# x and the query weights on ScalarE's DMA queue, the bias rows on SyncE's

## The chip, the cores and the metric

The kernel runs on the 8 cores of one Trainium2 chip. Every core runs the same program on its own rows; none waits for another. The metric is the device time in microseconds of the slowest core, so an improvement counts only if the slowest core has it.

## The reference, cut to what matters

A batch of 4 sequences of 256 rows and 256 features goes through a gated cross-attention of 16 heads of 16 features, and then through two cross-attention layers of 16 heads of 128 features, with a layer norm ahead of each, and a feed-forward part of width 1024. All in float32.

```python
# gated attention: queries from x, keys and values from the normalised context
an = layer_norm(ctx) * gamma + beta
x = x + tanh(gate) * (softmax(mask((x @ Wq.T) heads @ (an @ Wk.T) heads)) @ (an @ Wv.T)) @ Wo.T
# two layers: queries from the normalised x, keys and values from the raw context
for l in (1, 2):
    kh = concat([ctx @ wk + bk, bias_k]); vh = concat([ctx @ wv + bv, bias_v])
    x = x + softmax(((ln(x) @ wq + bq) @ kh.T) / sqrt(128)) @ vh @ wo + bo
out = x + gelu(ln(x) @ w_fc1 + b_fc1) @ w_fc2 + b_fc2
```

## The kernel before

Each core takes 128 rows of x of one sequence, and the 256 context rows of that sequence. The work is cut into heads: the gated part does 8 pairs of heads, each layer 8 pairs. Products of large weights are made in three passes of a high and a low part (`three_passes`, L269 to L273): ScalarE makes the high part of a half of a weight tile (wkH, wvH, L741), GpSimd or VectorE subtracts it from the raw tile to get the low part (wkL, wvL, L1124 and L1023). Weight tiles come in quads of heads, 512 KB each, into two buffers; a load goes out when both parts of the tile before the last have been made.

The order of every engine is written out by hand, and each engine works through its list in order. What matters here is the first part of it.

SyncE issues the loads one after the other (L358 to L376). The first ten have no wait: the two halves of the context rows (c_rows), x, the gated query weights w0q, the first 27 columns of the small parameters (prm), the gated key weights w0k, the other columns, the mask, the gated value weights w0v, and key weights 0 in two halves (wk_raw). Then it waits for beta_done, and writes beta_rows, a small table that GpSimd has made of the bias rows, to the chip's memory in 8 copies. Value weights 0 and 1 (wv_raw) follow, and `load_beta(0)`, which reads the table back and may go only when the write has landed (d_rows_out). Behind it stand key weights 1, w0o and the second beta.

ScalarE begins with a load of the bias rows bv_s (L793), a table load and two square roots of the layer norm of the context (L798). GpSimd makes an identity, clears a tile, waits for bv_s, subtracts (beta_s, L1140), and then waits for the other columns to prepare the key biases (kb_d, L1143).

TensorE begins with seven products that nobody reads (keep_warm, L456), transposes the context rows (L466), does three more such products, transposes x (L471), two more, transposes the normalised context rows (L477), makes the gated query from w0q (L485) and the first gated keys from w0k (L497). Then come the gated values from w0v (L504), which are ahead of the first gated scores (L531) in its order. The scores need q0mL and k0L from VectorE (L962, L967).

ScalarE splits key weights 0 (wkH, L741) ahead of the first exponentials (L750), and value weights 0 behind them.

Of the kernel before, what the change touches and what calls it, by code (L numbers as in the profile page):

```python
# [137 lines left out]
def build_program(nc, x_rows, x_t, ctx_rows, ctx_t, mask_rows, cols, ident_in, w0q, w0k, w0v, w0o,  # L138
                  wv, wk, wq, wo, bv_rows, out_rows, w1, w2, out):
    with ExitStack() as ctx:  # L140
        def sb(name, shape, dt=F32, on=ctx):
            return on.enter_context(nc.sbuf_tensor(name, shape, dt))

        def sem(name):
            return ctx.enter_context(nc.semaphore(name))
# [8 lines left out]
        def ring_bank(item):  # L154
# [5 lines left out]
        x = sb("x", [P, HID])  # L160
# [19 lines left out]
        bv_s, beta_s = sb("bv_s", [QUADS, 2, QW]), sb("beta_s", [QUADS, QW])  # L180
# [20 lines left out]
        w0q_s, w0k_s, w0v_s = [sb(n, [P, KT, HID], F32, gated) for n in ("w0q_s", "w0k_s", "w0v_s")]  # L201
# [16 lines left out]
        d_w0q, d_first, d_prm, d_w0k, d_w0v, d_w0o = [  # L218
            sem("d_" + n) for n in ("w0q", "first", "prm", "w0k", "w0v", "w0o")]
        d_crows = [sem(f"d_crows{t}") for t in range(TT)]  # L220
        c_dev, c_rs = sem("c_dev"), sem("c_rs")
        d_mask, d_x, d_rows, d_w1, d_w2, d_out = [
            sem("d_" + n) for n in ("mask", "x", "rows", "w1", "w2", "out")]
# [3 lines left out]
        d_bv, d_rows_out, d_wk_first = sem("d_bv"), sem("d_rows_out"), sem("d_wk_first")  # L227
# [64 lines left out]
        def split_count(n, halves):  # L292

            return n // WSLOTS * 2 + halves
# [7 lines left out]
        def half(ap, h):  # L302
            return ap[:, h * 512:(h + 1) * 512]

        def flat(ap):
            return ap.rearrange("p a b -> p (a b)")
# [4 lines left out]
        @block.sync  # L311
        def _(sp):
            def load_wv(n):
                if n >= 2:
                    sp.wait_ge(wv_hi[(n - 2) % WSLOTS], split_count(n - 2, 2))
                    sp.wait_ge(wv_lo[(n - 2) % WSLOTS], split_count(n - 2, 2))
                sp.dma_start(wv_raw[:, n % 2, :], wv[n]).then_inc(d_wv[n % 2], 16)

            def load_wk(n):
                if n >= 2:  # L320
                    sp.wait_ge(wk_hi[(n - 2) % WSLOTS], split_count(n - 2, 2))
                    sp.wait_ge(wk_lo[(n - 2) % WSLOTS], split_count(n - 2, 2))
                sp.dma_start(wk_raw[:, n % 2, :], wk[n]).then_inc(d_wk[n % 2], 16)

            def load_beta(n):
                if n >= 2:
                    sp.wait_ge(v_add, TT * (n - 2) + TT)
                if n == 0:
                    sp.wait_ge(d_rows_out, 16)
                src = beta_rows[n]  # L330
                spread = bass.AP(tensor=src.tensor, offset=src.offset, ap=[[QW, COPIES], [0, P // COPIES], [1, QW]])
                sp.dma_start(beta[:, n % 2, :], spread).then_inc(d_beta[n % 2], 16)

            def load_wq(n):
                if n >= 2:
                    sp.wait_ge(q_mm, 2 * (n - 2) + 2)
                sp.dma_start(wq_raw[:, n % 2, :], wq[n]).then_inc(d_wq[n % 2], 16)

            def load_wo(n, h):
                if n >= 2:  # L340
                    sp.wait_ge(wo_hi, 2 * (n - 2) + h + 1)
                    sp.wait_ge(wo_lo, 2 * (n - 2) + h + 1)
                sp.dma_start(half(wo_raw[:, n % 2], h), half(wo[n], h)).then_inc(d_wo[n % 2][h], 16)


            def load_rows():
                sp.dma_start(flat(rows_b[:, :, :]), bass.AP(tensor=out_rows.tensor, offset=out_rows.offset,
                                                            ap=[[0, P], [1, (LAYERS + 1) * HID]])).then_inc(d_rows, 16)

            def load_w1():  # L350
                sp.wait_ge(x_add, 1)
                sp.dma_start(flat(w1_s[:, :, :]), w1).then_inc(d_w1, 16)

            def load_w2():
                sp.wait_ge(x_add, 1)
                sp.dma_start(flat(w2_s[:, :, :]), w2).then_inc(d_w2, 16)

            for t in range(TT):  # L358
                sp.dma_start(c_rows[:, t, :], ctx_rows[:, t * HID:(t + 1) * HID]).then_inc(d_crows[t], 16)
            sp.dma_start(x[:, :], x_rows).then_inc(d_x, 16)  # L360
            sp.dma_start(flat(w0q_s[:, :, :]), w0q).then_inc(d_w0q, 16)
            sp.dma_start(prm[:, 0:C_FIRST], cols[:, 0:C_FIRST]).then_inc(d_first, 16)
            sp.dma_start(flat(w0k_s[:, :, :]), w0k).then_inc(d_w0k, 16)
            sp.dma_start(prm[:, C_FIRST:C_END], cols[:, C_FIRST:C_END]).then_inc(d_prm, 16)
            sp.dma_start(mask8[:, :], mask_rows).then_inc(d_mask, 16)
            sp.dma_start(flat(w0v_s[:, :, :]), w0v).then_inc(d_w0v, 16)
            sp.dma_start(half(wk_raw[:, 0, :], 0), half(wk[0], 0)).then_inc(d_wk_first, 16)
            sp.dma_start(half(wk_raw[:, 0, :], 1), half(wk[0], 1)).then_inc(d_wk[0], 16)
            sp.wait_ge(beta_done, 1)
            sp.dma_start(beta_rows, beta_s[:, :].unsqueeze(1).to_broadcast([QUADS, COPIES, QW])).then_inc(d_rows_out, 16)  # L370
            load_wv(0)
            load_wv(1)
            load_beta(0)
            load_wk(1)
            sp.dma_start(flat(w0o_s[:, :, :]), w0o).then_inc(d_w0o, 16)
            load_beta(1)  # L376

            done_at = {item[:2]: step for step in sorted(POOL_LO) for item in POOL_LO[step]}
            later = [(max(2 * (n - 2) + h, n + h - 2), load_wo, n, h) for n in range(1, QUADS) for h in range(2)]
            for n in range(2, QUADS):  # L380
                later += [(done_at[V, n - 2], load_wv, n), (BETA_AT[n], load_beta, n),
                          (done_at[K, n - 2], load_wk, n), (2 * (n - 2) - 1, load_wq, n)]
            later += [(-8, load_wq, 0), (-6, load_wq, 1), (-5, load_wo, 0, 0), (-5, load_wo, 0, 1)]
            later += [(5, load_w2), (7, load_w1), (-4.5, load_rows)]
            for step, load, *quad in sorted(later, key=lambda entry: entry[0]):
                load(*quad)
            sp.wait_ge(f2_add, 1)
            sp.dma_start(out, res[:, :]).then_inc(d_out, 16)
            sp.wait_ge(d_out, 16)
# [320 lines left out]
        def _(act):  # L710
# [79 lines left out]
                        key_hi(item[1])  # L790


            act.dma_start(flat(bv_s[:, :, :]), bv_rows).then_inc(d_bv, 16)  # L793
            act.wait_ge(consts, 2)
            load_table(ACT.Sqrt, 0)
            for t in range(TT):
# [444 lines left out]
```

## Time and profile before

| | us |
|---|---|
| median of three runs | 152.08 |
| lowest and highest run | 151.6, 153.22 |
| the profiled execution | 149.91 |
| its span, slowest core | 148.1 |
| its span, fastest core | 146.1 |

| engine | busy us | share of the span |
|---|---|---|
| TensorE (matmul) | 141.6 | 96% |
| VectorE | 104.3 | 70% |
| ScalarE | 102.5 | 69% |
| GpSimd | 72.1 | 49% |

The profile is of core 3, one of the two cores of 148.1 us. The span is the time from the first to the last instruction of a core; what the time holds beyond it lies around the program. The busy shares are averages: nearly all of TensorE's idle time is in the first quarter. The DMA engines moved 23.69 MB, 160 GB/s over the span.

### The profile page before, as it was taken

To read this page: it belongs to the slowest core of one execution; us is meant where nothing else is said; L and a number is where in the kernel's file an instruction comes from. 1 tells how busy PE (TensorE), PEld (TensorE's weight loads), DVE (VectorE), ACT (ScalarE), POOL (GpSimd) and SP (SyncE) were. 2 spreads that over 40 slices of the span, in tenths; PEclk is the share of its full clock that TensorE was granted. 3 is DMA by queue.
4 is the path that set the end of the run, shared out by engine and by line. 5 is a ranking of instruction groups with operands and counts; after the bars stand their busy time and mean duration, and the time that the engine had idled before them with its cause. 6 is when DMAs were issued, how large, how long until landed. Compare 5 with 4: busy or idle time off the path is not lost.

```text
span 148.1 us, 3316 instructions; the slowest of 8 cores (146.1 to 148.1 us)
## 1 busy us (share of the span) xinstructions
PE 141.6 (96%) x1096; PEld 128.7 (87%) x1096; DVE 104.3 (70%) x329; ACT 102.5 (69%) x278; POOL 72.1 (49%) x78
## 2 busy tenths in 40 slices
PE   7998997989999999999999999999999999999992
PEld 7976975758678999999999998998999999979892
DVE  1577878658565598968778956558989999843471
ACT  4567968397877579879767845856889667636650
POOL 5213665479351059838797950005869965300000
PEclk9999999999999999999999999999999999999999
DMA  4796697947499178987928952005848200000001
GB/s 97 214 242 259 166 298 238 304 171 237 157 264 279 68 231 198 236 280 181 344 100 215 332 232 82 0 0 175 321 128 232 73 4 0 0 0 0 4 0 35
DMA packets 9113, 23.69 MB, mean 160 GB/s; under 512 B 1216, under 2 KB 1856, under 8 KB 8840
## 3 DMA queue, kind: packets, MB, share of 16 engines
q1 hardware_dynamic: 9080, 23.45, 52.5%
q8 instruction: 9, 0.15, 0.4%
q14 instruction: 8, 0.07, 0.1%
q10 hardware_dynamic: 16, 0.03, 0.1%
HBM read 23.21 MB, written 0.26 MB: 159 GB/s over the span
## 4 chain that ended last, share of the span: by engine, by line
PE 63%; DMA 13%; ACT 7%; DVE 6%; issue 5%; SPq 3%; POOL 2%; ACTq 0%; DVEq 0%
PE ring L442 8%; PE a_ps L610 8%; DMA wv_raw<-wv 8%; PE ring L271 7%; PE ring L273 7%; PE ring L272 7%; PE pt_ps L516 5%; DMA wk_raw<-wk 5%; ACT pr L750 5%; DVE pr L907 3%; PE o_ps L271 3%; PE o_ps L273 3%; PE o_ps L272 3%; PE ring L696 3%; PE sc L273 2%
## 5 line engine op out<-in xcount | busy, mean ns | idle before, releaser
L1132 POOL TENSOR_TENSOR woL<-wo_raw,woH 128x512 fp32r<-128x512 f32 x15 | 19.2, 1280 | 26.4 <-DVE woH L947 26.4
L1124 POOL TENSOR_TENSOR wvL<-wv_raw,wvH 128x512 fp32r<-128x512 f32 x16 | 21.0, 1321 | 12.8 <-ACT wvH L741 12.8
L1124 POOL TENSOR_TENSOR wkL<-wk_raw,wkH 128x512 fp32r<-128x512 f32 x15 | 19.6, 1326 | 7.4 <-ACT wkH L741 7.2
L907 DVE TENSOR_SCALAR_CACHE_REDUCE pr<-pr,rs 128x256 f32<-128x256 f32 x48 | 21.1, 478 | 0.8
L271 PE MATMUL ring<-ctxH,wkH 128*128 128x256 f32 x64 | 19.1, 298 | 0.0
L273 PE MATMUL ring<-ctxH,wkL 128*128 128x256 f32 x64 | 17.9, 279 | 0.0
L272 PE MATMUL ring<-ctxL,wkH 128*128 128x256 f32 x64 | 17.9, 279 | 0.0
L750 ACT ACTIVATE pr<-sc,nb 128x257 f32<-128x257 f32 x32 | 14.9, 477 | 4.1 <-DVE nb L900 3.9
L758 ACT ACTIVATE pt<-pt_ps 128x512 f32<-128x512 f32 x24 | 14.3, 594 | 4.7 <-PE pt_ps L516 4.5
L442 PE MATMUL ring<-hT,wq_raw 128*128 128x128 f32 x128 | 16.9, 275 | 0.0
L923 DVE SCALAR_TENSOR_TENSOR kL<-ring,kH 128x512 fp32r<-128x512 f32 x16 | 11.0, 690 | 7.5 <-ACT kH L765 7.5
L610 PE MATMUL a_ps<-pt,v 128*128 128x128 f32 x120 | 16.0, 276 | 0.0
L516 PE MATMUL pt_ps<-ident,pr 128*128 128x128 f32 x96 | 15.1, 280 | 0.9 <-DVE pr L907 0.7
L442 PEld LDWEIGHTS ring<-hT,wq_raw 128*128 128x128 f32 x128 | 15.7, 191 | 0.2
L785 ACT ACTIVATE aH<-a_ps,prm 128x128 fp32r<-128x128 f32 x30 | 9.4, 366 | 8.5 <-PE a_ps L610 8.5
L610 PEld LDWEIGHTS a_ps<-pt,v 128*128 128x128 f32 x120 | 14.7, 191 | 0.3 <-issue 0.2
L516 PEld LDWEIGHTS pt_ps<-ident,pr 128*128 128x128 f32 x96 | 10.5, 141 | 3.8 <-DVE pr L907 3.1
L271 PE MATMUL ring<-wvH,ctxH 128*128 128x512 f32 x32 | 13.8, 431 | 0.0
L940 DVE SCALAR_TENSOR_TENSOR aL<-a_ps,prm,aH 128x128 fp32r<-128x128 f32 x30 | 9.1, 345 | 6.0 <-ACT aH L785 5.9
L273 PE MATMUL ring<-wvH,ctxL 128*128 128x512 f32 x32 | 12.6, 395 | 0.0
L272 PE MATMUL ring<-wvL,ctxH 128*128 128x512 f32 x32 | 12.6, 395 | 0.0
L916 DVE TENSOR_TENSOR v<-ring,beta 128x512 f32<-128x512 f32 x16 | 10.9, 685 | 2.0 <-PE ring L273 2.0
(136 smaller groups left out, 377.9 us busy)
## 6 DMA issues: line engine op xcount, KB each, us to landing
wv_raw<-wv SPq DMA_DIRECT2D x8, 512.0 KB, 7.4
wq_raw<-wq SPq DMA_DIRECT2D x8, 512.0 KB, 6.4
wo_raw<-wo SPq DMA_DIRECT2D x16, 256.0 KB, 5.2
wk_raw<-wk SPq DMA_DIRECT2D x7, 512.0 KB, 6.0
beta<-beta_rows SPq DMA_DIRECT2D x8, 256.0 KB
w_s<-w SPq DMA_DIRECT2D x2, 1024.0 KB, 8.0
wk_raw<-wk SPq DMA_DIRECT2D x2, 256.0 KB, 7.1
w0o_s<-w0o SPq DMA_DIRECT2D x1, 512.0 KB, 10.8
```

The source lines that it names most:

```text
L271: pe.matmul(dst, lhs[0], rhs[0], start=first, stop=False)
L272: pe.matmul(dst, lhs[0], rhs[1], start=False, stop=False)
L273: return pe.matmul(dst, lhs[1], rhs[0], start=False, stop=last)
L442: mm = pe.matmul(dst[:, h * P:(h + 1) * P], wq_raw[:, n % 2, c:c + HD], hT[:, kt, :], start=kt == 0, stop=kt == KT - 1)
L516: mm = pe.transpose(pt_ps[:, c:c + P], pr[:, s % 2, h, tt * P:(tt + 1) * P], ident[:, :])
L610: mm = pe.matmul(heads_bank(p, h), v[:, n % VSLOTS, tt, hh * HD:(hh + 1) * HD], pt[:, (G0 + p) % PT_SLOTS, (h * TT + tt) * P:(h * TT + tt ...
L750: e = act.activation(pr[:, s % 2, h, 0:width], src[:, h, 0:width], ACT.Exp, bias=nb[:, s % 2, h:h + 1], scale=scale, accum_out=sm[:, s % 2 ...
L758: act.activation(pt[:, s % PT_SLOTS, :], pt_ps[:, :], ACT.Copy).then_inc(pt_cp, 1)
L907: t = dve.tensor_scalar(pr[:, s % 2, h, 0:SEQ], pr[:, s % 2, h, 0:SEQ], rs[:, s % 2, h:h + 1], None, ALU.mult, ALU.add, accum_out=told[:, ...
L923: dve.scalar_tensor_tensor(kL[:, n % VSLOTS, hh:hh + 2, 0:SEQ], ring_bank((K, p))[:, :].rearrange("p (h t) -> p h t", h=2), SCALE, as_f32( ...
L1124: pool.tensor_tensor(half(flat(lo[:, n % WSLOTS]), h), half(raw[:, n % 2, :], h), as_f32(half(flat(hi[:, n % WSLOTS]), h)), ALU.subtract). ...
L1132: pool.tensor_tensor(half(flat(woL[:, n % 2]), h), half(wo_raw[:, n % 2], h), as_f32(half(flat(woH[:, n % 2]), h)), ALU.subtract).then_inc ...
```

## The change

The loads of x and w0q are issued by ScalarE, in place of the load of the bias rows, and the bias rows are loaded by SyncE behind w0k. SyncE's other loads keep their order. No wait is added or taken away, and no instruction of TensorE, VectorE or GpSimd moves.

```diff
             for t in range(TT):
                 sp.dma_start(c_rows[:, t, :], ctx_rows[:, t * HID:(t + 1) * HID]).then_inc(d_crows[t], 16)
-            sp.dma_start(x[:, :], x_rows).then_inc(d_x, 16)
-            sp.dma_start(flat(w0q_s[:, :, :]), w0q).then_inc(d_w0q, 16)
             sp.dma_start(prm[:, 0:C_FIRST], cols[:, 0:C_FIRST]).then_inc(d_first, 16)
             sp.dma_start(flat(w0k_s[:, :, :]), w0k).then_inc(d_w0k, 16)
+            sp.dma_start(flat(bv_s[:, :, :]), bv_rows).then_inc(d_bv, 16)
             sp.dma_start(prm[:, C_FIRST:C_END], cols[:, C_FIRST:C_END]).then_inc(d_prm, 16)
             sp.dma_start(mask8[:, :], mask_rows).then_inc(d_mask, 16)
             sp.dma_start(flat(w0v_s[:, :, :]), w0v).then_inc(d_w0v, 16)
...
-            act.dma_start(flat(bv_s[:, :, :]), bv_rows).then_inc(d_bv, 16)
+            act.dma_start(x[:, :], x_rows).then_inc(d_x, 16)
+            act.dma_start(flat(w0q_s[:, :, :]), w0q).then_inc(d_w0q, 16)
             act.wait_ge(consts, 2)
             load_table(ACT.Sqrt, 0)
```

SyncE's queue from its first load to the first read of beta, before; a row is a load with its tile, its source and its shape:

```order
L359 DMA c_rows<-ctx_rows 128x256 x2
L360 DMA x<-x_rows 128x256
L361 DMA w0q_s<-w0q 128x512
L362 DMA prm<-cols 128x27
L363 DMA w0k_s<-w0k 128x512
L364 DMA prm<-cols 128x128
L365 DMA mask<-mask_rows 128x256
L366 DMA w0v_s<-w0v 128x512
L367 DMA wk_raw<-wk 128x512
L370 DMA beta_rows<-beta_s 64x1x512 [waits beta_done]
L317 DMA wv_raw<-wv 128x1024 x2
L332 DMA beta<-beta_rows 128x1x512 [waits d_rows_out]
```

The same piece with the change:

```order
L359 DMA c_rows<-ctx_rows 128x256 x2
L360 DMA prm<-cols 128x27
L361 DMA w0k_s<-w0k 128x512
L362 DMA bv_s<-bv_rows 8x1024
L363 DMA prm<-cols 128x128
L364 DMA mask<-mask_rows 128x256
L365 DMA w0v_s<-w0v 128x512
L366 DMA wk_raw<-wk 128x512
L369 DMA beta_rows<-beta_s 64x1x512 [waits beta_done]
L317 DMA wv_raw<-wv 128x1024 x2
L332 DMA beta<-beta_rows 128x1x512 [waits d_rows_out]
```

Two loads are gone ahead of the first columns, one has come in ahead of the other columns; the second half of wk_raw follows the first in both and is left out. The wait for beta_done, which hangs on bv_s, stands where it stood.

ScalarE's start, before, where unread is the target of a small activation that brings a table in:

```order
L793 DMA bv_s<-bv_rows 8x1024
L724 ACT_TABLE_LOAD
L724 ACTIVATE unread<-eps 128x1 [waits consts]
L798 ACTIVATE ln_sd<-ln_mv,eps 128x1 [waits ln_agg] x2
L715 ACTIVATE anT<-ring,prm 128x256 [waits ln_tr,d_first]
```

And with the change:

```order
L792 DMA x<-x_rows 128x256
L793 DMA w0q_s<-w0q 128x512
L723 ACT_TABLE_LOAD
L723 ACTIVATE unread<-eps 128x1 [waits consts]
L798 ACTIVATE ln_sd<-ln_mv,eps 128x1 [waits ln_agg] x2
L714 ACTIVATE anT<-ring,prm 128x256 [waits ln_tr,d_first]
```

One issue more stands ahead of the first table load; nothing else moved on ScalarE.

## Rows read from the trace of the kernel before

**Rows 1.** Spans and granted clock of three cores.

```profile
core 0: 148.1 us, clock 0.981
...
core 3: 148.1 us, clock 1.000
...
core 5: 146.1 us, clock 1.000
```

**Rows 2.** Chain of waits, core 3: start us, us, what.

```profile
13.37 0.99 ACT pr L750 x4
...
17.92 11.62 DMA wv_raw<-wv
```

**Rows 3.** Timeline of TensorE, core 3: start us, us, instruction, idle before it.

```profile
4.21 1.06 PE L466 MATMUL o_ps<-ident,c_rows 128*128 128x128 f32 x4
5.06 1.49 PE L456 MATMUL sc<-zero 128*128 128x128 f32 x6
...
11.68 0.38 PE L531 MATMUL sc<-k0H,q0mH 32*128 32x256 f32 x2 [0.45 <-DVE k0L L967]
```

**Rows 4.** Timeline of SyncE's queue, core 3.

```profile
1.64 0.43 SPq L360 DMA_DIRECT2D x<-x_rows  x1
...
2.64 0.43 SPq L362 DMA_DIRECT2D prm<-cols  x1
...
5.94 0.82 SPq L370 DMA_DIRECT2D beta_rows<-beta_s  x1
6.82 2.73 SPq L317 DMA_DIRECT2D wv_raw<-wv  x2
13.38 0.62 SPq L332 DMA_DIRECT2D beta<-beta_rows  x1
```

**Rows 5.** DMA issues: count, KB each, us to landing; the last from 6.8:7.2.

```profile
c_rows<-ctx_rows SPq DMA_DIRECT2D x2, 128.0 KB, 2.6
...
x<-x_rows SPq DMA_DIRECT2D x1, 128.0 KB, 4.0
...
wv_raw<-wv SPq DMA_DIRECT2D x1, 512.0 KB, 7.8
```

**Rows 6.** Timeline of VectorE, core 3.

```profile
11.12 0.41 DVE L967 TENSOR_TENSOR k0L<-ring,k0H 128x256 fp32r<-128x256 f32 x1
...
13.15 0.08 DVE L982 DVE_READ_ACCUMULATOR2_ANT nb<- 128x1 f32 x1
```

**Rows 7.** Stretches, core 3: busy us by engine, then clock, DMA share, GB/s.

```profile
3.00:5.00 2.00, 2.00 (x11) 2.00 (x11) 1.45 (x6) 0.63 (x3) 1.27 (x1) 1.00 0.58 130
5.00:13.00 8.00, 7.34 (x48) 6.23 (x46) 4.70 (x15) 4.73 (x11) 0.97 (x4) 1.00 0.97 269
14.00:16.40 2.40, 2.40 (x17) 2.09 (x18) 2.37 (x11) 2.40 (x8) 1.12 (x2) 1.00 0.22 58
```

**Rows 8.** Waits of core 3, 0 to 35 us: total us, times, longest.

```profile
ACT wvH L741 <- DMA wv_raw<-wv: 2.3, 1, 2.3
...
PE o_ps L556 <- DMA w0o_s<-w0o: 0.8, 1, 0.8
```

**Rows 9.** Timeline of core 0: SyncE, VectorE and TensorE.

```profile
6.50 0.82 SPq L370 DMA_DIRECT2D beta_rows<-beta_s  x1
...
10.38 1.13 PE L504 MATMUL a_ps<-w0v_s,anT 128*128 128x256 f32 x4 [0.77 <-DMA w0v_s<-w0v]
...
10.79 0.41 DVE L967 TENSOR_TENSOR k0L<-ring,k0H 128x256 fp32r<-128x256 f32 x1
...
12.24 0.62 SPq L332 DMA_DIRECT2D beta<-beta_rows  x1
```

**Rows 10.** Timeline of GpSimd and ScalarE, core 3.

```profile
3.18 1.27 POOL L1140 TENSOR_TENSOR beta_s<-bv_s 8x512 f32<-8x512 f32 x1 [0.75 <-DMA bv_s<-bv_rows]
...
4.12 0.29 ACT L798 ACTIVATE ln_sd<-ln_mv,eps 128x1 f32<-128x1 f32 x1 [1.31 <-DVE ln_mv L994]
...
8.36 0.25 POOL L1143 TENSOR_TENSOR kb_d<-prm 128x32 f32<-128x32 f32 x1 [3.91 <-DMA prm<-cols]
```

## The prediction, made before the changed kernel ran

> **What bounds the kernel now.** I began with the page. The slowest cores span 148.1 us, the best 146.1, and two kinds of core are slow: core 3 at a granted clock of 1.000, core 0 at 0.981 [rows 1]. The execution took 149.91 us, so 1.8 us lie around the span; the median of the three runs is 152.08 us, 2.2 us above this execution. I work out a difference and take it off the median.
>
> Second, the chain of waits of core 3 [rows 2]. Its head is SyncE's list of issues and the landing of the first key weights, which ScalarE splits until 13.37 us; further on, at 17.92, stands an 11.62 us transfer of value weights 2. After 38 us it is nearly all TensorE. The change touches the first 10 us alone, so it pays only by what reaches TensorE through that head.
>
> Third, the timelines of the head, because a chain tells nothing of what is almost as late. x lands at 1.64 + 4.0 = 5.64 us [rows 4, 5]. But TensorE is busy with itself: the transposes of c_rows, and from 5.06 us three keep-warm products of about half a microsecond each, end near 6.4 us [rows 3], and only then come the transposes of x. From there to the end of the first gated keys at 9.9 us it has no wait at all. The first layer norm, the gated query and the gated keys are thus paced by TensorE's own order, not by x, w0q, w0k or the first columns. The first scores start at 11.68 us, after a wait of 0.45 us for VectorE's k0L, which ends at 11.12 + 0.41 = 11.53 [rows 3, 6]; VectorE works on TensorE's results until then and waits for no load.
>
> Fourth, the DMA engines [rows 7]: at 0.58 between 3 and 5 us, full between 5 and 13, at 0.22 between 14 and 16.4. The hole at 14 us has its cause in SyncE's queue: the load of beta may go only when beta_rows has landed, which is at 13.38 us [rows 4], and two loads of weights stand behind it. Core 3 pays for the hole: ScalarE waits 2.3 us for value weights 2, TensorE 0.8 us for w0o [rows 8].
>
> **The change, part by part.**
>
> *x and w0q leave SyncE.* The first columns, issued at 2.64 us, take x's slot at 1.64 [rows 4]: 1.0 us earlier, and w0k with them. One issue comes in behind (bv, about 0.47 us with its gap, as x's 0.43), so the other columns, the mask, w0v and both halves of key weights 0 start 0.5 us earlier. What x, w0q, the first columns and w0k gain is worth nothing: TensorE's own order hides it, as above. Were the keep-warm products gone, x would be the next to bind.
>
> *w0v.* On core 3 the scores wait for k0L anyway: 0. Core 0 waits 0.77 us for w0v before a block of 1.13 us whose last record overlaps the scores by 0.07, at 11.44; its k0L ends at 10.79 + 0.41 = 11.20 [rows 9]. At most 0.24 us.
>
> *Key weights 0.* ScalarE ends their split at 13.37 us; the maximum that its next step needs is there at 13.23 [rows 2, 6]. At most 0.14 us on core 3.
>
> *ScalarE.* It issues two loads instead of one: 0.47 us more ahead of its table load. Its first square root waits 1.31 us for VectorE [rows 10], so 0.84 us of cover are left. 0.
>
> *bv on SyncE, and what is queued behind it.* GpSimd could start on bv at 3.18 us [rows 10]. Now bv is issued at about 2.6. Its landing there is not shown. Lower bound: c_rows' 2.6 us in an empty queue, 5.2 us. Upper bound: GpSimd's next step waited until 8.36 us for the columns that stand behind bv in line [rows 10], 8.3 us. I take x's 4.0 us, the nearest row, since x stands behind 256 KB of c_rows as bv does behind 256 KB of w0k: 6.6 us. GpSimd subtracts for 1.27 us, so SyncE, which waits in order, issues beta_rows at 7.9 us (6.5 to 9.6) instead of 5.94: 2 us later (0.5 to 3.6). Value weights 0 and 1 go behind it (6.82 us becomes 8.8), then the wait for beta_rows' landing, beta, key weights 1, w0o. GpSimd's columns step, at 8.36 for its own load, stays behind beta's 7.9.
>
> Does the late issue reach the landings? This is where I choose. The engines are full from 5 to 13 us [rows 7] and must first move all up to key weights 0. Value weights 0 took 7.8 us from issue to landing [rows 5]; at 269 GB/s their 512 KB are 1.9 us, the rest is standing in line. Core 0 issues beta_rows 0.56 us later than core 3, yet has it landed 1.14 us earlier, 12.24 against 13.38 [rows 4, 9]: the line sets the landing, not the issue. And the line starts sooner: 2 us at 0.58 hold 0.84 us of idle engines. Bounds for beta_rows' landing: 0.84 us earlier, or, if its whole 7.4 us went with the issue, 2 us later (3.6 at the far bound). I take 0.4 us earlier, nearest to the 0.5 us by which the line is fed sooner.
>
> *Sum.* Core 3: up to 0.14 at key weights 0, and about 0.4 at w0o and value weights 2, where beta_rows' landing passes through one to one. Core 0, equally slow: 0.24 at w0v, and little behind. The slower of the two sets the time: 0.3 us less. That is 149.6 us for this execution and **151.8 us** for the median.
>
> **The rivals.**
>
> *Nothing moves (152.1 us).* The landings that come earlier are those with slack, and the full engines undo the rest. For it: the head paced by TensorE and VectorE. Against: the idle share at 3 to 5 us. The Trainium skill's page "DMA: Bandwidth & Descriptors", section "Issuing engines are not separate DMA queues", speaks for this one: loads issued from different engines run on the same 16 DMA engines, and a second issuer saves issue time alone. The trace agrees in so far as those engines read 0.97 from 5 to 13 us.
>
> *c_rows shares the engines (152.5 us).* If x and w0q take turns with c_rows, 256 to 384 KB more pass before its second half is in; at 269 GB/s that is 1.0 to 1.5 us, and it lands at 4.8 to 5.3 us instead of 1.19 + 2.6 = 3.8. TensorE wants it in the second half of its c_rows transposes, at 4.21 + 0.53 = 4.74 [rows 3]. So 0.1 to 0.5 us are lost on every core, 0.4 net at the upper end. Against: the first c_rows load is issued together with x, not after it. The same page, section "Queues, rings and completion order", has each DMA engine go round between its queues.
>
> *SyncE's wait decides (154.1 us).* The line runs dry before beta_rows arrives in it, and its landing goes with its issue: 2 us later. Beta, key weights 1 and w0o follow; core 3's waits for w0o and value weights 2 have no slack, so up to 2 us are paid. It decides from the moment at which beta_rows lands after 13.4 us, and reaches 1% at 14.9. For it: the hole at 14 us exists, and its length hangs on this one semaphore. Against: a line that is full until 13.
>
> *The hole closes (150.1 us).* Value weights 0 and 1, issued later, keep the engines busy while beta_rows lands earlier; core 3's two waits go and it ends as core 5 does, 2.0 us sooner [rows 1]. Against: core 0 is equally slow at a lower clock.
>
> **How the numbers follow.** Forecast 0.39, nothing 0.25, c_rows 0.12, SyncE's wait 0.12, the hole 0.12. The forecast's own range is 151.1 to 152.1. The wait's case spreads from 152.6 to 154.1 and beyond, so 0.10 of it is over 1%. The range, 150.0 to 153.4, leaves out the upper part of that case and little else. About 1% (1.5 us) is what a measurement of this kernel tells from no change, as its three runs spread from 151.6 to 153.22. Faster by over 1%: 0.14 (the hole, and a tail of the forecast); within 1%: 0.75; slower: 0.11.
>
> **What would show it.** Right: x's transposes still start when the keep-warm products end; the scores still start at k0L's end, near 11.6 us; SyncE issues beta_rows near 7.9; beta goes out at or before 13.4 on a core like 3. Wrong: beta_rows' landing follows its issue; the transposes of c_rows wait for their second half; ScalarE stands for value weights 0 at 14.6 us. I would be wrong in size if TensorE's pace in its keep-warm products changed, which nothing here prices.

## The result, and the profile after

The change made the kernel slower. Over 20 runs of each, the kernel before has a median of 149.85 us and the changed one 151.38 us; the ratio of undisturbed runs is 1.0139, with a 95% interval of 1.0105 to 1.0174, some 2 us. That ratio, like all those below, leaves out the runs of a kernel that are over 1.5% above its fastest, or in which one die (cores 0 to 3 or 4 to 7) is over 1% longer than the other at a lower clock. The forecast was 0.3 us less. The new median lies inside the stated range only because the kernel before, on more runs, is 2.2 us below the median of three from which the forecast was taken off.

The spans of the changed kernel, beside [rows 1]:

```profile
core 0: 148.2 us, clock 0.988
core 1: 149.2 us, clock 0.998
core 2: 147.7 us, clock 1.000
...
core 7: 150.1 us, clock 0.986
```

The mean of the eight spans went from 147.0 to 148.0 us. Core 2 is the clearest to read: it kept its full clock in both, its first scores start earlier than before (10.77 us against 11.79), and yet it took 1.4 us more (146.3 us before). SyncE's queue on core 2 of the changed kernel, as in [rows 4]; start, time to issue, what:

```profile
3.90 0.53 SPq L365 DMA_DIRECT2D w0v_s<-w0v  x1
4.47 0.43 SPq L366 DMA_DIRECT2D wk_raw<-wk  x1
4.94 0.44 SPq L367 DMA_DIRECT2D wk_raw<-wk  x1
8.72 0.81 SPq L369 DMA_DIRECT2D beta_rows<-beta_s  x1
9.57 2.38 SPq L317 DMA_DIRECT2D wv_raw<-wv  x2
13.18 0.62 SPq L332 DMA_DIRECT2D beta<-beta_rows  x1
```

From 5.38 to 8.72 us SyncE issues nothing: it waits for GpSimd's beta_s, which waits for bv. The waits of core 2 from 0 to 35 us say so (total, times, longest):

```profile
POOL beta_s L1140 <- DMA bv_s<-bv_rows: 5.0, 1, 5.0
ACT wvH L740 <- DMA wv_raw<-wv: 3.9, 2, 2.2
```

The DMA engines run out of work in that time. Core 1 of the changed kernel, columns as in [rows 7]; the last two numbers are the DMA share and the GB/s:

```profile
10.00:11.00 1.00, 1.00 (x8) 0.90 (x7) 0.84 (x2) 0.95 (x4) 0.01 (x1) 1.00 0.06 18
11.00:12.00 1.00, 1.00 (x5) 0.54 (x3) 0.93 (x4) 0.83 (x3) 0.25 (x1) 1.00 0.78 88
```

The same core before, where value weights 0 and 1 had been in line since 7 us:

```profile
10.00:11.00 1.00, 0.20 (x3) 0.16 (x4) 0.73 (x3) 0.63 (x2) 0.00 (x0) 1.00 1.13 260
```

Over the eight cores the share between 10 and 11 us is 0.94 to 1.18 before and 0.06 to 0.80 after. The bytes fell on every core, also where the share stayed near 0.8: 260 to 365 GB/s before, 18 to 154 after. How this reaches TensorE is on core 2's ScalarE, changed kernel; the bracket is the idle time before the instruction and what ended it:

```profile
15.40 1.15 ACT L740 ACTIVATE wvH<-wv_raw 128x512 fp32r<-128x512 f32 x2 [1.68 <-DMA wv_raw<-wv]
16.46 0.49 ACT L749 ACTIVATE pr<-s,nb 128x256 f32<-128x256 f32 x1
```

ScalarE's order is fixed: the split of value weights 0 stands ahead of the next softmax piece, pr, which needs no weights. VectorE scales pr and TensorE transposes it. TensorE's timeline on core 2:

```profile
18.72 0.66 PE L515 MATMUL pt_ps<-ident,pr 128*128 128x128 f32 x4 [0.83 <-DVE pr L907]
```

TensorE stood 0.83 us for a softmax that was held behind a weight split that was held behind a load that was held behind bv. The first of ScalarE's two waits in the list above is this one, 1.68 us. The two microseconds around it, after and then before:

```profile
18.00:20.00 2.00, 1.28 (x8) 1.15 (x9) 1.96 (x9) 1.64 (x6) 1.54 (x2) 1.00 0.99 352
```

```profile
18.00:20.00 2.00, 2.00 (x17) 1.64 (x16) 1.16 (x7) 0.82 (x3) 1.34 (x2) 1.00 1.04 355
```

This stop alone did not lengthen core 2: it used up the 1.0 us by which its scores had started earlier, and the first product with w0o starts at 24.40 us, against 24.60 before. The 1.4 us come at ScalarE's second wait, 2.22 us for value weights 2, and at the second product with w0o, which hangs on ScalarE. Changed kernel, then before:

```profile
29.09 1.15 ACT L740 ACTIVATE wvH<-wv_raw 128x512 fp32r<-128x512 f32 x2 [2.22 <-DMA wv_raw<-wv]
31.44 0.70 PE L555 MATMUL o_ps<-w0o_s,a 128*128 128x256 f32 x2 [0.84 <-ACT a L819]
```

```profile
27.15 1.15 ACT L741 ACTIVATE wvH<-wv_raw 128x512 fp32r<-128x512 f32 x2
30.74 0.70 PE L556 MATMUL o_ps<-w0o_s,a 128*128 128x256 f32 x2
```

The fourth such product starts at 42.35 us against 40.98, 1.4 us late as the span is. Value weights 2 go out at 18.72 us instead of 17.96, since their buffer is free only when value weights 0 have been split. And the line ahead of them is longer: from 0 to 18 us core 2's DMA engines move 193 GB/s against 222, an estimated 0.5 MB less, about one load of value weights.

Two other things are new in the trace. The second half of c_rows comes late on most cores; core 3's TensorE, where [rows 3] had the transposes in one piece:

```profile
6.53 0.44 PE L465 MATMUL o_ps<-ident,c_rows 128*128 128x128 f32 x2 [1.74 <-DMA c_rows<-ctx_rows]
```

And core 7's granted clock falls to 0.57, mostly its 1.2 GHz level, over four microseconds:

```profile
16.00:20.00 4.00, 4.00 (x19) 3.49 (x18) 3.75 (x16) 3.02 (x11) 2.41 (x2) 0.57 1.00 237
```

Core 7 is the slowest of this execution, and its ScalarE waits for no value weights. Its first scores, changed kernel and then before:

```profile
14.00 0.38 PE L530 MATMUL sc<-k0H,q0mH 32*128 32x256 f32 x2 [0.93 <-DVE k0L L967]
```

```profile
11.70 0.39 PE L531 MATMUL sc<-k0H,q0mH 32*128 32x256 f32 x2 [0.93 <-DVE k0L L967]
```

They are 2.3 us late, behind the late c_rows (TensorE waits 1.44 us for them at 6.28 us). The four microseconds at 0.57 are worth an estimated 4 × 0.43 = 1.7 us. Together that is about the 3.9 us by which its span is longer (150.1 against 146.2). So the changed kernel loses in two ways, on different cores: by the held loads, and by c_rows.

### The profile page after: what moved, and what is told of

Its sections match the earlier page's. It is cut to its first block, busy times and chain, and to the rows that moved or that the text cites. A ratio compares the mean times of both kernels' runs of the same rounds, so it can differ in the third digit from the quotient of the medians.

```text
span 150.1 us, 3316 instructions; the slowest of 8 cores (146.6 to 150.1 us)
## 1 busy us (share of the span) xinstructions
PE 143.2 (95%) x1096; PEld 130.7 (87%) x1096; DVE 104.0 (69%) x329; ACT 102.4 (68%) x278; POOL 72.0 (48%) x78
## 4 chain that ended last, share of the span: by engine, by line
PE 78%; DVE 7%; ACT 5%; issue 4%; DMA 3%; SPq 0%; ACTq 0%; DVEq 0%
PE ring L271 9%; PE ring L272 9%; PE ring L273 9%; PE ring L441 8%; PE a_ps L609 8%; PE pt_ps L515 7%; DMA c_rows<-ctx_rows 3%; ACT pr L749 3%; PE sc L455 3%; PE o_ps L271 3%; PE o_ps L273 3%; PE o_ps L272 3%; DVE pr L907 3%; PE sc L530 3%; PE ring L695 3%
## 5 line engine op out<-in xcount | busy, mean ns | idle before, releaser
L1124 POOL TENSOR_TENSOR wkL<-wk_raw,wkH 128x512 fp32r<-128x512 f32 x15 | 19.6, 1321 | 6.1 <-ACT wkH L740 6.1
L271 PE MATMUL ring<-ctxH,wkH 128*128 128x256 f32 x64 | 19.7, 308 | 0.0
L272 PEld LDWEIGHTS ring<-ctxL,wkH 128*128 128x128 f32 x64 | 12.5, 195 | 0.1
```

The source lines that it names most:

```text
L271: pe.matmul(dst, lhs[0], rhs[0], start=first, stop=False)
L272: pe.matmul(dst, lhs[0], rhs[1], start=False, stop=False)
L1124: pool.tensor_tensor(half(flat(lo[:, n % WSLOTS]), h), half(raw[:, n % 2, :], h), as_f32(half(flat(hi[:, n % WSLOTS]), h)), ALU.subtract). ...
```

## The experiments

Ratios are against the kernel before, run beside it on the same chip, in 5 rounds each; the first row is the result from above. One more kernel, x_after_rows, ran once and has no ratio.

| kernel | bv is | x, w0q on | beta's read-back | ratio (95%) |
|---|---|---|---|---|
| changed | on SyncE, behind w0k | ScalarE | first | 1.0139 (1.0105–1.0174) |
| bv_on_sync | on SyncE, behind w0k | SyncE | first | 1.0147 (1.0086–1.0207) |
| bv_early_on_sync | on SyncE, behind c_rows | SyncE | first | 0.9991 (0.9953–1.0029) |
| bv_stays | on ScalarE | ScalarE | first | 1.0025 (0.9988–1.0063) |
| only_w0q | on ScalarE | SyncE, ScalarE | first | 1.0055 (1.0016–1.0095) |
| beta_later | on ScalarE | SyncE | behind key weights 1, w0o | 0.9938 (0.9909–0.9966) |
| bv_stays_beta_later | on ScalarE | ScalarE | behind | 0.9963 (0.9926–0.9999) |
| split_rows_beta_later | on ScalarE | SyncE | behind | 0.9936 (0.9898–0.9973) |
| after_beta_later | on SyncE, behind w0k | ScalarE | behind | 1.0111 (1.0045–1.0176) |
| weights_ahead | on SyncE, behind w0k | ScalarE | first | 1.0298 (1.0260–1.0336) |
| all_ahead | on SyncE, behind w0k | ScalarE | behind all | 1.0200 (1.0147–1.0253) |

### The two halves of the change, each alone

bv_stays, the kernel before with x and w0q on ScalarE behind bv:

```diff
-            sp.dma_start(x[:, :], x_rows).then_inc(d_x, 16)
-            sp.dma_start(flat(w0q_s[:, :, :]), w0q).then_inc(d_w0q, 16)
...
             act.dma_start(flat(bv_s[:, :, :]), bv_rows).then_inc(d_bv, 16)
+            act.dma_start(x[:, :], x_rows).then_inc(d_x, 16)
+            act.dma_start(flat(w0q_s[:, :, :]), w0q).then_inc(d_w0q, 16)
```

> x and w0q go to ScalarE's queue, but behind the bias rows, which stay there in first place. Theory A (shared engines: x and w0q take turns with the context rows on the 16 DMA engines): the second half of c_rows still lands 1 to 3 us late, TensorE waits 0.3 to 1.9 us in its c_rows transposes, and the time is 0.5 to 1.5 us above before (ratio 1.003 to 1.010). Theory B (held queue: the bias rows' late landing holds SyncE, the line of loads runs dry near 10 us and value weights 0 come late): beta_rows is issued by 6.5 us again, no hole at 10 us, and the time is that of before (within 0.3 us), or up to 0.5 us less. Theory C (neither; the profiled difference is dips of the granted clock): as before within 0.3 us, c_rows late or not.

bv_on_sync, the kernel before with bv alone moved:

```diff
             sp.dma_start(flat(w0k_s[:, :, :]), w0k).then_inc(d_w0k, 16)
+            sp.dma_start(flat(bv_s[:, :, :]), bv_rows).then_inc(d_bv, 16)
...
-            act.dma_start(flat(bv_s[:, :, :]), bv_rows).then_inc(d_bv, 16)
```

> Only the bias rows move: SyncE loads them behind w0k; x and w0q stay where they were and ScalarE issues no load. Theory A: c_rows land as before, no wait in their transposes, time as before (within 0.3 us). Theory B: SyncE issues beta_rows near 8.5 to 9.5 us, the DMA engines' share falls under 0.4 somewhere between 10 and 12 us, ScalarE waits 1 to 2.5 us for value weights 0, and the time is 0.7 to 1.7 us above before (ratio 1.005 to 1.011). Theory C: as before within 0.3 us. If A and B both hold, bv_stays and this one together make up the 2.1 us of the change.

bv alone gives a loss as large as the whole change, 1.0147, more than the 1.005 to 1.011 that I expected; x and w0q behind bv give 1.0025, not told from nothing. The second is not quite the other half of the change: x goes out one issue later than in the changed kernel, and VectorE takes the second half of c_rows at 5.44 us at the latest, not at 6.70. On core 1 of bv_on_sync the queue shows the same hole, and SyncE's first load after it is as late as in the changed kernel:

```profile
5.87 0.44 SPq L369 DMA_DIRECT2D wk_raw<-wk  x1
9.28 0.81 SPq L371 DMA_DIRECT2D beta_rows<-beta_s  x1
10.13 2.34 SPq L317 DMA_DIRECT2D wv_raw<-wv  x2
13.82 0.62 SPq L332 DMA_DIRECT2D beta<-beta_rows  x1
```

Seven of its cores wait 2.5 to 5.0 us for value weights. In bv_stays SyncE issues beta_rows at 4.93 to 5.01 us on every core, and no line runs dry at 10 us (shares of 0.97 and more from 10 to 11). It does at 14 us, on four cores (0.12 to 0.21), where the kernel before has two such (0.22 and 0.29). Core 3:

```profile
14.00:16.40 2.40, 2.40 (x20) 2.13 (x19) 2.36 (x9) 2.40 (x8) 1.12 (x2) 1.00 0.12 38
```

These four cores' ScalarE waits 1.2 to 2.2 us for value weights 2. The two slowest cores, 3 and 5 (148.5 and 148.2 us), are among them, and their c_rows are on time.

only_w0q leaves x where it was:

```diff
-            sp.dma_start(flat(w0q_s[:, :, :]), w0q).then_inc(d_w0q, 16)
...
             act.dma_start(flat(bv_s[:, :, :]), bv_rows).then_inc(d_bv, 16)
+            act.dma_start(flat(w0q_s[:, :, :]), w0q).then_inc(d_w0q, 16)
```

> w0q alone goes to ScalarE's queue, behind the bias rows; x stays on SyncE. ScalarE's extra bytes beside the context rows are 256 KB instead of 384. Theory A: the second half of c_rows is late by a part of what it is in bv_stays (0.5 to 2 us instead of 1 to 3), TensorE's wait is under 1 us, and the time lies between before and bv_stays, 0 to 0.7 us above before. Theory B and C: as before within 0.3 us.

It came out at 1.0055, and the second half of c_rows is as late as in bv_stays or later. That it would be less late with fewer bytes beside it was wrong. Core 1 shows what that can cost: VectorE takes the second half at 6.25 us, ScalarE waits for no value weights, the clock stays full, and the span is 148.8 us, against 145.7 to 146.4 on six of the others. It need not cost: core 3, below, has it 1.5 us late and spans 146.2 us. VectorE takes it at 3.7 to 4.2 us on every core before; this is VectorE on core 3 of only_w0q:

```profile
3.33 0.43 DVE L992 BATCH_NORM_STATS2 ln_st<-c_rows 128x6 f32<-128x256 f32 x1 [2.31 <-DMA c_rows<-ctx_rows]
...
5.46 0.43 DVE L992 BATCH_NORM_STATS2 ln_st<-c_rows 128x6 f32<-128x256 f32 x1 [1.49 <-DMA c_rows<-ctx_rows]
```

### bv in SyncE's queue, but where it lands early

If the wait is the cause and not the queue that carries bv, an early place on SyncE must cost nothing:

```diff
                 sp.dma_start(c_rows[:, t, :], ctx_rows[:, t * HID:(t + 1) * HID]).then_inc(d_crows[t], 16)
+            sp.dma_start(flat(bv_s[:, :, :]), bv_rows).then_inc(d_bv, 16)
...
-            act.dma_start(flat(bv_s[:, :, :]), bv_rows).then_inc(d_bv, 16)
```

> As bv_on_sync (the bias rows on SyncE, nothing on ScalarE), but behind the context rows and ahead of x instead of behind w0k, so that they stand behind 256 KB instead of 1 MB. Theory B: GpSimd starts on them at 4 to 5 us instead of 7.5 to 9, beta_rows is issued at 5.5 to 7 us, there is no hole at 10 us, ScalarE's wait for value weights 0 is under 0.5 us, and the time is within 0.004 of before. If what costs is that the bias rows are on SyncE's queue at all, wherever, the time stays near 1.010 to 1.015.

0.9991. Core 2's queue, to be read against the changed kernel's above:

```profile
5.77 0.43 SPq L369 DMA_DIRECT2D wk_raw<-wk  x1
6.25 0.81 SPq L371 DMA_DIRECT2D beta_rows<-beta_s  x1
7.10 1.83 SPq L317 DMA_DIRECT2D wv_raw<-wv  x2
11.88 0.63 SPq L332 DMA_DIRECT2D beta<-beta_rows  x1
```

GpSimd starts on bv at 3.9 to 5.4 us and SyncE never stops for more than 0.4 us. The same load in the same queue costs 1.5% behind w0k and nothing ahead of x. So a late bv is shown to cost by itself as much as the whole change. How much of the changed kernel's loss goes with its later c_rows is not shown: no run has x and w0q first on ScalarE's queue and bv early.

### Which of the held loads matters

weights_ahead takes the changed kernel and moves the first wait behind value weights 0 and 1:

```diff
-            sp.wait_ge(beta_done, 1)
-            sp.dma_start(beta_rows, beta_s[:, :].unsqueeze(1).to_broadcast([QUADS, COPIES, QW])).then_inc(d_rows_out, 16)
             load_wv(0)
             load_wv(1)
+            sp.wait_ge(beta_done, 1)
+            sp.dma_start(beta_rows, beta_s[:, :].unsqueeze(1).to_broadcast([QUADS, COPIES, QW])).then_inc(d_rows_out, 16)
             load_beta(0)
```

> The changed kernel, with SyncE's loads of value weights 0 and 1 moved ahead of its wait for beta_done and the write of beta_rows; x and w0q stay on ScalarE's queue. Theory B (the wait that holds SyncE is what costs the 1.4%): the loads go out near 5.5 us, the DMA share at 10 to 11 us is over 0.8 again, ScalarE waits under 0.5 us for value weights 0 although the bias rows are as late as before, and the time falls to 1.000 to 1.006 of the kernel before; what is left is the late c_rows, and a hole behind value weights 1, since beta_rows now lands later (14 to 16 us). Theory A (the late c_rows cost it): the time stays at 1.010 or more.

I was wrong by far: 1.0298, the slowest in the table. ScalarE no longer waits for value weights 0, as expected. But the queue has a second wait, for beta_rows' landing, with key weights 1, w0o and value weights 2 behind it. Core 7:

```profile
5.42 1.36 SPq L317 DMA_DIRECT2D wv_raw<-wv  x2
9.23 0.80 SPq L371 DMA_DIRECT2D beta_rows<-beta_s  x1
15.77 0.60 SPq L332 DMA_DIRECT2D beta<-beta_rows  x1
16.41 0.57 SPq L323 DMA_DIRECT2D wk_raw<-wk  x1
```

beta_rows now stands in line behind 1 MB of value weights and lands 6.5 us after its issue; meanwhile nothing new is issued, and the line runs dry there instead, on all eight cores (0.03 to 0.21):

```profile
14.00:16.40 2.40, 2.40 (x18) 1.92 (x17) 2.37 (x11) 2.40 (x9) 1.30 (x2) 1.00 0.04 15
```

Value weights 2 then come late: core 7's ScalarE waits 5.6 us for them. So I moved both waits behind all four loads, all_ahead:

```diff
-            sp.wait_ge(beta_done, 1)
-            sp.dma_start(beta_rows, beta_s[:, :].unsqueeze(1).to_broadcast([QUADS, COPIES, QW])).then_inc(d_rows_out, 16)
             load_wv(0)
             load_wv(1)
-            load_beta(0)
             load_wk(1)
             sp.dma_start(flat(w0o_s[:, :, :]), w0o).then_inc(d_w0o, 16)
+            sp.wait_ge(beta_done, 1)
+            sp.dma_start(beta_rows, beta_s[:, :].unsqueeze(1).to_broadcast([QUADS, COPIES, QW])).then_inc(d_rows_out, 16)
+            load_beta(0)
```

> The changed kernel, with value weights 0 and 1, key weights 1 and w0o all ahead of the wait for beta_done; only then beta_rows is written and beta read. Theory B: no hole at 10 us and none at 14; ScalarE does not wait for value weights 0; the price moves to beta, which VectorE wants near 20.9 us: the write goes out at 8 to 13 us, lands by 17, and beta by 20 to 21. Time 0.996 to 1.006 of before. If beta is late, VectorE waits for it and the time is above that.

1.0200, wrong again in the same way. Core 3:

```profile
8.96 0.80 SPq L373 DMA_DIRECT2D beta_rows<-beta_s  x1
17.91 1.24 SPq L332 DMA_DIRECT2D beta<-beta_rows  x2
19.28 0.49 SPq L323 DMA_DIRECT2D wk_raw<-wk  x1
19.87 0.37 SPq L317 DMA_DIRECT2D wv_raw<-wv  x1
```

The holes at 10 and 14 us are shut (0.83 to 0.98 at 14 to 16.4), but beta_rows stands 9 us in line and value weights 2 go out at 19.6 to 21.4 us, against 17.6 to 18.4 before. A third hole has opened instead: from 18 to 20 us, while SyncE waits for the late landing, the share is 0.02 to 0.25 on all eight cores. Each time the wait only changed what it held.

### The second wait by itself

beta_later is the kernel before with beta's read-back moved behind two loads that don't need it:

```diff
-            load_beta(0)
             load_wk(1)
             sp.dma_start(flat(w0o_s[:, :, :]), w0o).then_inc(d_w0o, 16)
+            load_beta(0)
```

> The kernel before with one change on SyncE: the loads of key weights 1 and w0o go ahead of the wait for beta_rows' landing and the first load of beta. Theory B says that this wait starves the line of loads: the DMA share between 14 and 16.4 us goes from 0.22 (core 3) and 0.29 (core 6) to over 0.8 on all cores, w0o is never waited for, ScalarE's wait for value weights 2 falls under 0.5 us, and the time is 0 to 1 us below before. If the wait costs nothing on the cores that set the time, the ratio is 1.000 within 0.003.

0.9938, faster than both kernels. Core 3, whose queue waited for the landing ahead of key weights 1 in [rows 4]:

```profile
6.88 2.48 SPq L317 DMA_DIRECT2D wv_raw<-wv  x2
9.40 0.82 SPq L323 DMA_DIRECT2D wk_raw<-wk  x1
10.27 0.45 SPq L374 DMA_DIRECT2D w0o_s<-w0o  x1
12.60 1.36 SPq L332 DMA_DIRECT2D beta<-beta_rows  x2
```

Its window 14 to 16.4 us, where [rows 7] has a share of 0.22:

```profile
14.00:16.40 2.40, 2.40 (x18) 2.30 (x19) 2.37 (x11) 2.31 (x8) 0.94 (x1) 1.00 0.96 328
```

No core's ScalarE waits for value weights any more.

The same edit on bv_stays (bv_stays_beta_later) and on the changed kernel (after_beta_later):

> bv_stays and beta_later together: x and w0q on ScalarE's queue behind the bias rows, and key weights 1 and w0o ahead of the wait for beta_rows' landing. With the hole at 14 us shut, what is left between this kernel and beta_later (0.994) is the cost of x and w0q beside c_rows alone. Theory A at the size of the single runs (c_rows' second half up to 2 us late on one to three of eight cores): 0.3 to 0.6% above beta_later, 0.997 to 1.000 of before. If sharing costs nothing, 0.994.

> The changed kernel with key weights 1 and w0o ahead of the wait for beta_rows' landing. The wait for beta_done, near 8.5 to 9.5 us, stays ahead of value weights 0. Theory B in its full form: SyncE has two waits and each makes its own hole in the line; this shuts the second one and leaves the first. DMA share at 10 to 11 us under 0.8 on most cores as in the changed kernel, ScalarE waits 0.5 to 2.5 us for value weights 0, but w0o and value weights 2 come 1 to 2 us earlier than in the changed kernel. The time falls from 1.014 of before to 1.003 to 1.010. If the first wait were harmless, 0.998, as bv_stays_beta_later.

0.9963 and 1.0111. With the second wait out of the way, the slowest core of bv_stays is as early as that of beta_later (146.9 us in the mean for both), so what bv_stays had lost was mostly that wait. The two kernels here differ in bv's place, and in that x and w0q go out one issue earlier on ScalarE: 1.5% with the second wait out of the way, as it was 1.1 to 1.5% with it in place. Not all of it is bv's: core 3 of after_beta_later, the slowest with 148.8 us, waits for no value weights, takes c_rows' second half at 6.14 us and starts its scores at 14.26. The 1.0111 is just above what I had put down. beta_later does not rescue the changed kernel, since its first wait is as long as before: core 5's TensorE stands 1.5 us at 18 to 20 us, busy 0.53 of 2.

```profile
18.00:20.00 2.00, 0.53 (x7) 0.36 (x4) 1.47 (x8) 1.95 (x5) 1.56 (x2) 1.00 0.98 303
```

split_rows_beta_later adds to beta_later that ScalarE issues the second half of c_rows, ahead of bv:

```diff
-            for t in range(TT):
-                sp.dma_start(c_rows[:, t, :], ctx_rows[:, t * HID:(t + 1) * HID]).then_inc(d_crows[t], 16)
+            sp.dma_start(c_rows[:, 0, :], ctx_rows[:, 0:HID]).then_inc(d_crows[0], 16)
...
+            act.dma_start(c_rows[:, 1, :], ctx_rows[:, HID:2 * HID]).then_inc(d_crows[1], 16)
```

> The kernel before, with the second half of c_rows on ScalarE's queue ahead of the bias rows, and with the loads of key weights 1 and w0o ahead of the wait for beta_rows' landing (as in beta_later). The halves of c_rows then go out together. Where the scores start at k0L's end, paced by TensorE's own products from 4.2 us on, an earlier c_rows buys nothing: I expect the time of beta_later (0.994 of before, within 0.003). A gain beyond that would say that the head is paced by c_rows on some core; a loss that the bias rows, 0.45 us later, matter, or that the halves slow each other.

0.9936: nothing beyond beta_later.

### Is it the sharing that delays c_rows

x_after_rows issues x and w0q from ScalarE only when the second half of c_rows has landed:

```diff
+            act.wait_ge(d_crows[1], 16)
+            act.dma_start(x[:, :], x_rows).then_inc(d_x, 16)
+            act.dma_start(flat(w0q_s[:, :, :]), w0q).then_inc(d_w0q, 16)
```

> As bv_stays, but ScalarE issues x and w0q only when both halves of c_rows have landed. A look at the head alone. Theory A: VectorE takes up the second half of c_rows within 0.7 us of the first on all eight cores, as before (in bv_stays it is over 1 us later on three cores), and TensorE never waits in its c_rows transposes. If c_rows are late on some cores for another reason than x and w0q beside them, one to three cores still show it. x then lands near 7 us, and TensorE waits for it there (0.3 to 1 us), which tells nothing of the change.

With nothing beside it, VectorE takes the second half at 3.69 to 4.17 us on all eight cores, 0.56 us behind the first, and TensorE never waits for it. In the kernels that load w0q beside it the same step comes at 3.9 to 6.7 us. So it is x and w0q on the second queue that delay c_rows. They are not the only thing that can: in bv_on_sync, where ScalarE issues no load, core 2 takes the second half at 4.83 us, 1.80 us behind the first. In total the kernel is slow, 154.4 us in its one run, as x itself now comes too late; core 3:

```profile
5.06 1.34 PE L454 MATMUL sc<-zero 128*128 128x128 f32 x6
9.40 0.61 PE L469 MATMUL sc<-ident,x 128*128 128x128 f32 x2 [3.00 <-DMA x<-x_rows]
```

```profile
9.00:16.00 7.00, 5.34 (x23) 5.08 (x24) 2.45 (x6) 1.66 (x5) 0.00 (x0) 0.54 0.72 237
```

After those 3 us of standing, TensorE's granted clock is 0.54 from 9 to 16 us (the second fence, a window of the same core).

### What every core's span says

Each run lists span and mean granted clock of every core. Over the runs that the ratios take, with the kernel before as it ran beside the experiments:

| kernel | runs | mean span | mean of the slowest | slowest of those at full clock | spans with a clock under 0.993 |
|---|---|---|---|---|---|
| before | 36 | 146.5 | 147.6 | 147.6 | 0 of 288 |
| changed | 19 | 148.3 | 149.5 | 148.9 | 25 of 152 |
| bv_on_sync | 6 | 148.6 | 150.7 | 149.2 | 11 of 48 |
| bv_early_on_sync | 6 | 146.5 | 147.2 | 147.2 | 0 of 48 |
| bv_stays | 11 | 146.7 | 148.3 | 148.3 | 0 of 88 |
| beta_later | 8 | 146.3 | 146.9 | 146.9 | 0 of 64 |

The last column must not be read as an effect of the change. Over all its 57 runs the kernel before has 26 of 456 spans with such a clock, of 0.965 to 0.977, 150.5 us in the mean, in 20 runs; each of these runs is over 1.5% above the fastest, and so in none of the ratios. The changed kernel's falls are smaller (0.986 to 0.989) and its fastest run is 2 us higher, so its runs with a fall stay in. The like comparison is of cores at full clock: the slowest of them is 1.3 us behind (148.9 − 147.6), the mean one 1.5 us (148.0 against 146.5). The other 0.6 of the 1.9 us between the slowest cores is a fallen clock, in 13 of 19 runs, and how much of that the change brought is not shown. For bv_on_sync the slowest at full clock is 1.6 us behind, for bv_early_on_sync 0.4 us ahead, so the comparison of the two stands without the clock.

## Why the prediction was wrong, point by point

- **What paces the head.** Right, with one exception. The keep-warm products and TensorE's own order hide x, w0q and the first columns. On core 2 x's transposes start at 5.49 us, when the keep-warm products end, and the first scores at 10.77 against 11.79, without any gain to the span. The exception is c_rows: on cores 1, 3 and 7, where its second half came latest, the scores start at 12.8 to 14.0.
- **ScalarE's second issue at 0.** Right: 0.41 and 0.46 us, and its first square root still waits for VectorE, 1.00 us on core 2.
- **The landing of bv and beta_rows' issue.** GpSimd starts on bv at 7.3 to 8.2 us, not 6.6; beta_rows is issued at 8.6 to 9.5, not 7.9. x's 4.0 us was too short for 32 KB behind 256 KB of w0k: 4.7 to 5.6 us from issue to use. Both ends of the stated bound held.
- **"Does the late issue reach the landings?"** This is the step that failed. I took beta_rows' landing 0.4 us earlier, because the engines were full from 5 to 13 us [rows 7]. They were full up to about 10 us of loads already in line, and from there on of value weights 0 and 1, the very loads that the wait would hold back. Taken away, they leave a hole: 0.06 to 0.80 at 10 to 11 us. beta_rows landed at 13.2 to 14.0 us, against 11.6 to 13.4, later on every core by 0.1 to 2.4 us; on core 3, which the forecast follows, by 0.4 us, where I had 0.4 us earlier. The rule of the Trainium skill's page "DMA: Bandwidth & Descriptors", section "Issuing engines are not separate DMA queues", that I set beside it (a second issuing engine saves issue time alone) was not the point: the trace agrees that x and w0q on ScalarE gain nothing, but what changed was how long the first issuer waits.
- **Who pays.** The sum has no term for value weights 0; I wrote only that they go behind beta_rows. The rows in hand said that they had no slack: issued at 6.82 us and 7.8 us on the way [rows 4, 5] they land at 14.6, and core 3's ScalarE begins their split at 14.60. With the change the split starts at 15.4 to 17.1 us instead of 14.3 to 15.0. That is the missing term: it holds the softmax, and by the buffer it makes value weights 2 late, for which ScalarE waits 0.7 to 2.2 us on seven cores. On core 2 that second wait is the whole 1.4 us. Value weights 2 were in my sum, with the wrong sign.
- **The rival "SyncE's wait decides".** It had 0.12. The line ran dry, as it says; the landing went with the issue only in part (2.3 to 3.5 us later at the issue, 0.1 to 2.4 at the landing). By its own rule, landings at 13.2 to 14.0 us would have cost 0.6 us at most, so that its price of 2 us is near the measured 2 us is luck. "A line that is full until 13" was the wrong reason to hold it low.
- **The rival "c_rows shares the engines".** It happened too: the second half came 0.8 to 2.8 us late (core 1: 6.70 against 3.92), where I had 1.0 to 1.5 us, and TensorE waits for it on six cores. The Trainium skill's page "DMA: Bandwidth & Descriptors", section "Queues, rings and completion order", has each DMA engine take turns between its queues. x_after_rows agrees, 0.56 us behind the first half with nothing on the second queue; core 2 of bv_on_sync, 1.80 us with nothing there either, does not follow from it. I had priced it at 0.1 to 0.5 us. On core 7 the scores came 2.3 us late by it; over whole kernels it was not told from nothing in bv_stays, and 0.55% in only_w0q.
- **Size alone.** A changed pace of TensorE was left unpriced. A fallen clock is in 0.6 of the 1.9 us between the slowest cores; whether the change brought it is not shown.

**What stays open.** Why a core's clock falls and its neighbour's does not: TensorE of cores 0 and 3 of the changed kernel is busy 0.85 and 0.79 of the 2 us from 4 to 6, and only core 0's clock fell, at 14 us. The kernel before has such falls too, and deeper ones. How much of the changed kernel's loss is the held loads and how much c_rows is open, as said above. How the loss splits between value weights 0 and the loads behind them was not tried by itself; weights_ahead and all_ahead each brought in a new wait.

## What to carry to other kernels

A wait in an in-order queue of loads costs every load behind it, so before a producer is moved back, list what is queued behind the wait that hangs on it; and when a window reads "DMA engines full", take out the loads that the change itself delays before calling it cover. A round trip through memory (write, wait, read back) belongs behind the loads that don't need it, but ahead of those that are due when it lands: two loads moved ahead of it gained 0.6%; four, with the write itself late, took the changed kernel from 1.4% to 2.0% above the one before, a difference that the intervals do not quite tell apart.

## What the runs showed of the hardware that I had not expected

- A small load is not quick behind large ones. 32 KB of bv, issued at 2.6 us behind 256 KB of w0k, let GpSimd start at 7.4 us on core 2, where alone on ScalarE's queue bv was there at 3.2 [rows 10].
- A second queue's 256 KB (only_w0q) delays the last part of a 256 KB load by up to 2.3 us, very unevenly: on the eight cores VectorE takes c_rows' second half between 3.9 and 6.25 us.
- beta_rows' 128 KB took 4.5 us to land in the changed kernel (core 2), 6.5 behind 1 MB of value weights, and 9 behind the four loads of all_ahead.
- Where TensorE stood up to 3.4 us for x (x_after_rows), six of eight cores had their clock fall to its 1.2 GHz level (0.50) within the next few microseconds. In the kernel before, where it stands less, the clock fell too, but more rarely: 26 of 456 spans have a mean of 0.965 to 0.977, and the execution of [rows 1] has core 0 at 0.981.
